# A top-2 router moved into another stage's pipeline, in 32 units on VectorE, and a query projection taken in pieces

### What does this kernel compute?

```python
def _L1_ffn_ref(hidden_states, router_w, router_b, expert_w, expert_b):
    ...                                  # T tokens h of width 256, E = 8, O = 256
    logits = (h @ router_w.T + router_b).reshape(T, O, E)
    probs = jax.nn.softmax(logits.astype(jnp.float32), axis=-1)
    w, sel = jax.lax.top_k(probs, TOP_K)
    w = w / jnp.sum(w, axis=-1, keepdims=True)
    c = jnp.zeros((T, E), dtype=h.dtype).at[t_idx, sel].add(w)
    expert_out = jnp.einsum('th,eoh->teo', h, expert_w) + expert_b[None, :, :]
    final = jnp.einsum('te,teo->to', c, expert_out)

def _L3_attn_ref(hidden_states, wq_a, ...):
    q = rms_norm(hidden_states @ wq_a, q_a_norm_w) @ wq_b
    ...                                  # compressed keys and values, rope on half of each head
    attn = softmax(query_states @ key_states.T * SOFTMAX_SCALE)
    return (attn @ value_states) @ wo
```

### Which lines change?

`slot_router_stage` is gone. Its work is cut into 32 units (8 token tiles times 4 groups of 64 outputs); each is two matmuls of 128x512 on TensorE into one bank of `gain` (PSUM), one exponential of 128x512 on ScalarE, and 15 passes on VectorE, most over 128x512, that stand between the entries of `delta_stage`; GpSimd takes no part. Two units run per key head, and the router's weights come in four loads. The scratch for the state update and a unit's logits share the bank, so `state_gain` waits until the unit has been taken out. Some constants become local to their stages, and the first chunk's decays are no longer loaded. In latent attention the first matmuls wait for their own weights alone, ScalarE loads one table ahead, the normalisation on GpSimd is one pass instead of two, and the queries of the next head pair are taken in four VectorE and two ScalarE pieces, one piece per step. The core of the diff:

```diff
-            sp.dma_start(wl[:, :, :], w_lat).then_inc(lat_loaded, 16)
+            sp.dma_start(wl[:, :, :], w_lat).then_inc(wl_loaded, 16)
...
-                    for t in range(2):
-                        ins = pool.tensor_scalar(probs[u % 4][:, t, :], probs[u % 4][:, t, :], rden[u % 4][:, t:t + 1], None, ALU.mult)
-                    ins.then_inc(scaled, 1)
+                    pool.tensor_tensor(probs[u % 4][:, :, :], probs[u % 4][:, :, :], rden[u % 4][:, :, None].broadcast_to([P, 2, SEQ]),
+                                       ALU.mult).then_inc(scaled, 1)
...
-            pe.wait_ge(lat_loaded, 64)
+            pe.wait_ge(wl_loaded, 16)
...
+            pe.wait_ge(lat_loaded, 48)
...
+            act.preload_act_table_set("natural_log_exp_and_others")
...
-                for n in project_slots(u):
-                    turn_queries(n)
+                for part in range(4):
+                    for n in project_slots(u - part):
+                        turn_queries(n, part)
...
-def slot_router_stage(nc, C, router_w, router_b, combine):
...
+RO = 64
+DVE_ROUTE = {e: i + 1 for i, e in enumerate(
+    ("taken", "largest", "less", "tied", "top", "below", "rest", "second", "total", "inverse", "both", "kept",
+     "weighted", "summed", "added"))}
...
+            def load_router(c):
+                if c:
+                    sp.wait_ge(r_pe, NT * c)
+                    dve_done(sp, NT * c - 1, "taken")
+                cols = slice(c * RO * NE, (c + 1) * RO * NE)
+                sp.dma_start(rw[:, :, :], router_w[:, :, cols]).then_inc(rw_in, 16)
+                sp.dma_start(rb[:, :], router_b[None, cols].broadcast_to([P, RO * NE])).then_inc(rw_in, 16)
...
+            def route(i):
+                if routing(i):
+                    pe.wait_ge(rw_in, 32 * (i // NT + 1))
+                    if i:
+                        dve_done(pe, i - 1, "taken")
+                    S_ready.wait(pe, i // 2 - 1 + i % 2, 2 if i % 2 else 3)
+                    t = i % NT
+                    for k in range(KD):
+                        ins = pe.matmul(gain[:, 1, :], C.xnT[:, k, t * P:(t + 1) * P], rw[:, k, :], start=(k == 0), stop=(k == KD - 1))
+                    ins.then_inc(r_pe, 1)
...
+                    unit = 2 * n + (c == 2)
+                    if c != 1 and routing(unit):
+                        dve_done(pe, unit, "taken")
...
                     chunk_output(n - 1, 2)
+                    route(2 * n)
                     turn(n, 0, 0)
...
                     invert_round(n, 1, 7)
+                    route(2 * n + 1)
                     turn_core(n - 1, 2)
...
+            def choose(i):
+                if routing(i):
+                    dve_done(act, i, "less")
+                    act.activation(p[:, :, :], p[:, :, :], ACT.Exp).then_inc(r_act, 1)
...
+            def route(i, event):
+                if not routing(i):
+                    return
+                c, t = i // NT, i % NT
+                if event == "taken":
+                    dve.wait_ge(r_pe, i + 1)
+                    dve.wait_ge(rw_in, 32 * (c + 1))
+                    if i:
+                        dve_done(dve, i - 1, "kept")
+                    ins = dve.tensor_tensor(p[:, :, :].rearrange("p o e -> p (o e)"), gain[:, 1, :], rb[:, :], ALU.add)
+                if event == "largest":
+                    dve_done(dve, i, "taken")
+                    if i:
+                        dve_done(dve, i - 1, "weighted")
+                    ins = dve.tensor_reduce(top[:, :], p[:, :, :], AX.X, ALU.max)
+                if event == "less":
+                    dve_done(dve, i, "largest")
+                    ins = dve.tensor_tensor(p[:, :, :], p[:, :, :], wide_out(top), ALU.subtract)
+                if event == "tied":
+                    dve.wait_ge(r_act, i + 1)
+                    bits = p[:, :, :].bitcast(I32)
+                    ins = dve.scalar_tensor_tensor(out=bits, in0=bits, scalar=-NE, in1=C.tie[:, None, :].broadcast_to([P, RO, NE]),
+                                                   op0=ALU.bitwise_and, op1=ALU.bitwise_or)
+                if event == "top":
+                    dve_done(dve, i, "tied")
+                    ins = dve.tensor_reduce(top[:, :], p[:, :, :], AX.X, ALU.max)
+                if event == "below":
+                    dve_done(dve, i, "top")
+                    if i:
+                        dve_done(dve, i - 1, "summed")
+                    ins = dve.tensor_tensor(keep[:, :, :], p[:, :, :], wide_out(top), ALU.is_lt)
+                if event == "rest":
+                    dve_done(dve, i, "below")
+                    ins = dve.tensor_tensor(keep[:, :, :], keep[:, :, :], p[:, :, :], ALU.mult)
+                if event == "second":
+                    dve_done(dve, i, "rest")
+                    ins = dve.tensor_reduce(second[:, :], keep[:, :, :], AX.X, ALU.max)
+                if event == "total":
+                    dve_done(dve, i, "second")
+                    ins = dve.tensor_tensor(top[:, :], top[:, :], second[:, :], ALU.add)
+                if event == "inverse":
+                    dve_done(dve, i, "total")
+                    ins = dve.reciprocal(top[:, :], top[:, :])
+                if event == "both":
+                    dve_done(dve, i, "second")
+                    ins = dve.tensor_tensor(keep[:, :, :], p[:, :, :], wide_out(second), ALU.is_ge)
+                if event == "kept":
+                    dve_done(dve, i, "both")
+                    ins = dve.tensor_tensor(keep[:, :, :], keep[:, :, :], p[:, :, :], ALU.mult)
+                if event == "weighted":
+                    dve_done(dve, i, "kept")
+                    ins = dve.tensor_tensor(keep[:, :, :], keep[:, :, :], wide_out(top), ALU.mult)
+                if event == "summed":
+                    dve_done(dve, i, "weighted")
+                    ins = dve.tensor_reduce(part[:, :], keep[:, :, :].rearrange("p o e -> p e o"), AX.X, ALU.add)
+                if event == "added":
+                    dve_done(dve, i, "summed")
+                    if c:
+                        ins = dve.tensor_tensor(combine[:, :, t], combine[:, :, t], part[:, :], ALU.add)
+                    else:
+                        ins = dve.tensor_copy(combine[:, :, t], part[:, :])
+                ins.then_inc(r_dve, 1)
...
+                even, odd, before = 2 * n, 2 * n + 1, 2 * n - 1
                 if pair == 0:
                     start_pair(n, 0)
                     add(n - 2, 3)
                     reduced(n - 1, 2)
+                    route(before, "both")
                     invert_round(n, 0, "PT1")
+                    route(before, "kept")
+                    route(before, "weighted")
                     convolve(n + 1, 0, 3)
+                    route(before, "summed")
+                    route(before, "added")
                     invert_round(n, 0, "PT2")
                     values(n - 1, 2)
                     convolve(n + 1, 0, 2)
...
                     convolve(n + 1, 0, 1)
                     invert_round(n, 0, "X4")
                     convolve(n + 1, 0, 0)
+                    route(even, "taken")
+                    route(even, "largest")
                     invert_round(n, 0, "X5")
+                    route(even, "less")
                     invert_round(n, 0, "XT6")
                     reduced(n - 1, 3)
+                    route(even, "tied")
+                    route(even, "top")
                     gate(n + 1, 0)
                     take_keys(n, 0, 0)
                     invert_round(n, 0, "X7")
                     values(n - 1, 3)
+                    route(even, "below")
+                    route(even, "rest")
                     convolve(n + 1, 2, 3)
                     invert_round(n, 0, "XT8")
                     convolve(n + 1, 2, 2)
+                    route(even, "second")
+                    route(even, "total")
+                    route(even, "inverse")
                     take_keys(n, 0, 1)
                     convolve(n + 1, 2, 1)
                     invert_round(n, 0, "X9")
                     convolve(n + 1, 2, 0)
+                    route(even, "both")
+                    route(even, "kept")
+                    route(even, "weighted")
+                    route(even, "summed")
+                    route(even, "added")
                     gate(n + 1, 1)
                     gate_z(n - 1, 0, 0)
                     gate_z(n - 1, 0, 1)
...
                     gate_core(n - 1, 2)
                     gate_core(n - 1, 3)
                     normed(n + 1, 0)
+                    route(odd, "taken")
+                    route(odd, "largest")
+                    route(odd, "less")
                     invert_round(n, 1, "XT8")
                     take_keys(n, 1, 1)
                     add(n - 1, 0)
                     normed(n + 1, 1)
+                    route(odd, "tied")
                     invert_round(n, 1, "X9")
                     add(n - 1, 1)
```

(61 more changed lines are left out.)

218 lines of the change are left out of this document (79 added, 139 removed).

### What did one profiled run look like?

The page is one execution under the profiler, slowest core; times in us unless marked ns, Lnnn a source line. Parts: engine busy times, 40 slices in busy tenths (PEclk is TensorE's granted clock), DMA queues, the critical chain, the costliest instruction groups (busy, mean ns, idle before and its releaser), DMA issues. The chain is left out here.

```text
span 3168.5 us, 69502 instructions
## 1 busy us (share of the span) xinstructions
PE 2663.8 (84%) x30086; PEld 1868.5 (59%) x30086; DVE 1752.5 (55%) x2543; ACT 982.9 (31%) x2031; POOL 1083.3 (34%) x835
## 2 busy tenths in 40 slices
PE   4789936999999999999999999784177884977998
PEld 2545513677777777777777777621164554864574
DVE  2512235666656666666666665379747516445633
ACT  2221013444344444434444433200000330114641
POOL 1222202545445445435444534235402220003740
PEclk9869967999999999999999999996588977998999
DMA  1332001000000000000000000100013002321001
GB/s 44 61 102 66 0 8 36 22 28 26 12 22 29 29 29 25 19 15 29 28 29 26 28 6 22 35 0 0 10 37 80 2 5 63 116 63 45 1 1 45
DMA packets 41377, 98.64 MB, mean 31 GB/s; under 512 B 9524, under 2 KB 21310, under 8 KB 38215
## 3 DMA queue, kind: packets, MB, share of 16 engines
q1 hardware_dynamic: 38616, 86.88, 9.0%
q0 software_dynamic: 1840, 6.29, 0.7%
q10 hardware_dynamic: 640, 1.32, 0.2%
HBM read 86.70 MB, written 7.77 MB: 30 GB/s over the span
## 5 line engine op out<-in xcount | busy, mean ns | idle before, releaser
L2174 PE MATMUL delta_side<-xnT,delta_w 128*128 128x512 f32 x512 | 255.2, 623 | 9.6 <-DMA delta_cw<-in_l_conv 7.6
L2633 DVE SCALAR_TENSOR_TENSOR delta_conv<-delta_pad,delta_cw,delta_conv 128x1024 f32<-128x1024 f32 x144 | 244.8, 1700 | 0.8
L2093 POOL TENSOR_TENSOR delta_decn<-delta_dec,delta_sbeta 128x512 f32<-128x512 f32 x32 | 48.2, 1506 | 456.6 <-ACT delta_dec L2507 456.6
L427 PE MATMUL f_gu<-xnT,f_w 128*128 128x512 f32 (+1 forms) x368 | 173.5, 617 | 24.9 <-DVE f_hid L496 13.5
L2110 POOL TENSOR_TENSOR delta_kqg<-delta_kkq,delta_eg 128x512 f32<-128x512 f32 x96 | 177.6, 1878 | 0.0
L2450 ACT ACTIVATE delta_pad<-delta_side 128x512 f32<-128x512 f32 x128 | 76.5, 599 | 245.0 <-PE delta_side L2174 245.0
L996 POOL TENSOR_SCALAR mla_probs<-mla_probs,mla_rden 128x256 f32<-128x256 f32 x128 | 119.7, 954 | 87.9 <-DVE mla_rden L1267 87.8
L1439 PE MATMUL slotx_y<-slotx_w,xnT 128*128 128x256 f32 x256 | 58.3, 392 | 100.6 <-DMA slotx_w<-in_l_we 100.6
L2174 PEld LDWEIGHTS delta_side<-xnT,delta_w 128*128 128x128 f32 x512 | 88.4, 191 | 91.2 <-issue 83.3
L486 DVE SCALAR_TENSOR_TENSOR f_sig<-f_sig,f_gu 128x512 f32<-128x512 f32 (+1 forms) x46 | 31.6, 686 | 197.7 <-ACT f_sig L454 197.7
L2687 DVE TENSOR_TENSOR delta_inv<-delta_inv,delta_ring 128x512 f32<-128x512 f32 x160 | 109.2, 683 | 57.1 <-PE delta_ring L2206 57.0
(11 more groups left out here) (431 smaller groups left out, 6495.1 us busy)
## 6 DMA issues: line engine op xcount, KB each, us to landing
delta_eg<-decay_rows SPq DMA_DIRECT2D x16, 1024.0 KB, 4.8
mix_w<-in_l_w SPq DMA_DIRECT2D x16, 768.0 KB, 5.0
delta_w<-in_l_win SPq DMA_DIRECT2D x16, 512.0 KB, 3.8
mix_w<-in_l_w SPq DMA_DIRECT2D x16, 384.0 KB, 5.4
delta_wz<-in_l_win SPq DMA_DIRECT2D x16, 256.0 KB, 5.3
delta_wo<-in_l_wout SPq DMA_DIRECT2D x16, 256.0 KB, 2.6
f_weight<-combine_rows_d POOLq DMA_DIRECT2D x5, 512.0 KB, 33.3
q_rows<-p_out SPq DMA_DIRECT2D x4, 512.0 KB, 2.6
```

The costliest lines, as they stand in the source:

```text
L427: ins = pe.matmul(gu[s % 2][0:n, g, :], w[:, j, k, g, 0:n], C.xnT[:, k, h * 512:(h + 1) * 512], start=(k == 0), stop=(k == KD - 1))
L2174: ins = pe.matmul(side[:, h, :], w[:, k, f, :], C.xnT[:, k, half(h)], start=(k == 0), stop=(k == KD - 1))
L2633: ins = dve.scalar_tensor_tensor(out=a, in0=p[:, :, tap:tap + SEQ], scalar=cw[:, f, tap:tap + 1], in1=a, op0=ALU.mult, op1=ALU.add)
```

### How long did it take before?

| | before |
| --- | --- |
| median of 3 runs | 3172.34 us (3171.44 to 3173.74) |
| profiled execution | 3170.21 us, its span 3168.5 us, granted clock 0.922 |
| TensorE (PE) busy | 2663.8 us, 84% |
| VectorE (DVE) busy | 1752.5 us, 55% |
| GpSimd (POOL) busy | 1083.3 us, 34% |
| ScalarE (ACT) busy | 982.9 us, 31% |

### Did it help?

Run time went down by 4.4%.

The changed kernel takes 3033.21 us (median of 4 executions, 3014.68 to 3047.91), the kernel before 3172.06 us (median of 4, 3171.44 to 3173.74): a ratio of 0.9558, 95% interval 0.95 to 0.9617. The profiled execution took 3040.98 us, its span is 3039.3 us, so it is one of the longer ones.

What follows compares the result with a forecast made beforehand. The prediction took TensorE to bound the delta rule, with the router stage alone on the path; it summed 3172 - 230 + 32 + 25 - 12 = 2987 us, with a range of 2945 to 3035 us.

Steps and rivals of the forecast that it cites:

- The prediction took 230: Between delta rule and experts: the router stage stands alone on the path, so about 230 us disappear.
- The router's cost inside the delta rule: Delta rule: the moved router work costs about 32 us of TensorE matmuls and about 25 us of late VectorE results.
- TensorE's matmuls, predicted 32 us: Delta rule: four 128x512 matmuls take 1.98 us, so the router's 64 add about 32 us.
- TensorE bounds the stage and pays for added work: Delta rule: TensorE is busy 196.9 of 200 us, so its extra work is paid in full, about 32 us.
- VectorE's results coming late, predicted 25 us: Delta rule: results TensorE waits for come late now and then, about 25 us in all.
- the passes fit into VectorE's idle time: Delta rule: 290 us of router passes fit into some 530 us of idle VectorE, which goes to some 85% busy.
- the estimate of 1 to 2 us per head: Delta rule: late VectorE results cost 1 to 2 us per key head, about 25 us.
- 290 us were forecast: Delta rule, VectorE: eleven 512-element passes and four smaller ones take about 9 us per unit, 290 us for 32 units.
- such a stretch: Delta rule: VectorE passes overlapping GpSimd can be longer; the same pass takes 4.50 us beside a GpSimd multiplication, against 2.29 us.
- Latent attention, predicted 12 us off: Latent attention: avoiding a 9.4 us wait for an unneeded load, loading the table ahead and the pieces save 12 us.
- The way to the other side: Delta rule: router passes delay inversion by 18 us in all 16 heads, adding 290 us, kernel about 3250; slower: chance 0.03.

### Why was the prediction right in direction and range, and 46 us too low?

**The main cause of the gain.** The router stage stood alone between the delta rule and the experts; in its 235.0 us VectorE was busy 194.9 us, TensorE 106.1 and ScalarE 15.3. With the router inside the delta rule the first expert matmul starts 3.7 us after the delta rule's end instead of 235.0 us: 231.3 us are gone. The prediction took 230. The kernel gained 139 us and not 231, since the router's work came back elsewhere.

**The main cause of the shortfall.** The router's cost inside the delta rule was taken as 57 us (32 for TensorE's matmuls and 25 for VectorE's lateness) and came out at 104.7 us: that stage grew from 1566.4 to 1671.1 us. Both terms were about half of what they are, and runs of each half alone show it. The median of 3033.21 us is inside the forecast range of 2945 to 3035 us by 2 us, and two of the four executions (3040.98 and 3047.91 us) are above it: that it fell inside is luck. The router's cost was 48 us too low, a loss of some 20 us lay in a stage that the sum left alone, and a gain in latent attention 10 us larger than forecast took part of this back.

- *TensorE's matmuls, predicted 32 us, measured 56.5.* The step that failed is the count: four records of 128x512 in 1.98 us were read as four matmuls, but a float32 matmul of the program leaves two records. The line of the router's own matmuls shows it afterwards: one unit is two matmuls in the program, four records, 1.99 us, and there are 32 units, 64 us in all. With the matmuls kept and 13 of the 15 passes left out the delta rule took 1622.9 us, 56.5 us more than before. That TensorE bounds the stage and pays for added work was right; what is missing from the 64 us fills a wait for a VectorE result that fell from 17.4 to 8.7 us. The Trainium skill states on its page "FP8 and Floating Point Precision", in "TensorE Precision Notes", that true FP32 takes four passes through the array. The trace shows no pass by itself, only two records and 0.99 us for the 512 columns of one matmul, so it neither confirms nor refutes the four.
- *VectorE's results coming late, predicted 25 us, measured 51.4.* With the passes kept and the matmuls left out the delta rule took 1617.8 us, 51.4 us more than before. That the passes fit into VectorE's idle time was right (busy share 84% in the steady part, 85% forecast). The failed step is the estimate of 1 to 2 us per head: a steady head lost 2.55 us (97.15 us in place of 94.60), and the first two heads and the last brought the other 18 us. TensorE waits at fixed places in every head, 18.7 us over the stage for the inverse and 12.0 us for its factors, where these two waits were 0.7 and 0.8 us before. The passes themselves were too small in the sum as well: 290 us were forecast (eleven passes over 512 elements in a unit and four small ones), 362 us were measured (twelve and three). Most took 0.69 us, but beside GpSimd two of them took 2.07 and 2.73 us in one unit of nearly every head; the prediction named such a stretch and gave it no price. In the head shown with the profile after, the stretched router pass (2.06 us), and behind it a pass of the stage's own that took 2.65 us, and never over 1.23 us before or with the router's matmuls alone, stand ahead of the inverse for which TensorE then waits 1.04 us. How much of the 51.4 us is this stretch and how much the strict order alone no run separates. The last head adds more than its share, since no next head's projections are left to fill TensorE's time; there the changed kernel's trace shows router passes ahead of results that TensorE waits for:

```profile
2108.77 0.68 DVE L2674 TENSOR_TENSOR delta_R<-delta_vv,delta_gain 128x512 f32<-128x512 f32 x1
...
2109.50 1.97 PE L2267 MATMUL delta_value<-delta_R,delta_inv 64*64 64x128 f32 x16 [2.78 <-DVE delta_R L2674]
...
2111.54 1.07 DVE L2769 TENSOR_REDUCE delta_part<-delta_keep 128x8 f32<-128x512 f32 x1
...
2113.46 2.08 PE L2282 MATMUL delta_gain<-delta_v,delta_kd 64*128 64x128 f32 x16 [1.99 <-DVE delta_v L2680]
```

  TensorE waited 2.78 and 1.99 us there, and its next blocks took about 2 us, with a granted clock of 0.68 from 2108 to 2112 us and 0.50, which is 1.2 GHz, from 2112 to 2116, where such a block took 1.0 to 1.2 us at the full clock. From the last convolution pass to the end the delta rule takes 159.9 us, before 143.7.

**Latent attention, predicted 12 us off, measured 22.4.** The mechanism was right and the size was not. Of it 10.7 us lie ahead of the first scores (41.4 us before, 30.7 after); 6.1 of these are the shorter wait for the first weights (9.38 us before, 3.32 after), and the rest was not taken apart. The other 11.7 us lie in the loop over the heads (166.1 us before, 154.4 after), where TensorE's idle time is gone: it was busy 154.3 of 166.0 us there before and 149.8 of 151.0 after. The query pieces and the single normalising pass both act there, and no run has one of them alone. The prediction started from a wait of 9.4 us for the weights and so left little to the loop. With the old stage put back it took 207.6 us again.

**A stage that nobody edited.** In the profiled execution the mixture stage of layer 2 took 215.9 us instead of 195.0, since TensorE's granted clock fell to half and rose again once in each of seven groups of its loop, which then took 13.69 us instead of 10.39. Nothing in the diff points at it. With a pause that makes TensorE idle 2.10 us instead of 1.01 ahead of the first group, the changed kernel's stage took 198.0 us and the kernel 3016.64 us. That fits the 17 us between that time and the median of 3033.21, and the scatter: 8 us with the pause, 33 us without. It is not proof, since each has four executions, not known to be from one chip, and on the chip of the pauses the kernel before alone ranged over 47 us.

**The way to the other side**, to a slower kernel, was that the passes would hold up the inversion in every head by their whole 18 us, stretched by GpSimd, for 290 us in all. They held it up in every head, but by about 2.6 us and not 18. They were stretched too, three- and fourfold, but two of the 30 passes of a head and not all.

The sum with the measured terms: 3172 - 231 + 105 - 22 - 4 = 3020 us without the mixture's loss, and 3041 us with its 21 us, next to the profiled execution's 3040.98 us, from whose own stretches the terms are taken. The 4 us lie ahead of the delta rule, where other traces differ by as much: 477.3 to 481.1 us with the change, 480.3 and 482.1 without. So they are not shown to come from an edit.

### What carries over to other kernels?

A stage that stands alone and is bound by one engine is worth moving into a pipeline that another engine bounds: here 231 us were taken off for 105 us put on. Price it twice, by the bounding engine's added work (counted from records of the very same operation, with the program's matmuls beside the number of records) and by the lateness of the filling engine; with VectorE at 84% in strict order the lateness (51 us) cost nearly as much as the work (56 us). Read the mean and the longest of a pass beside its median: here the median of 0.69 us hid that nearly half of two kinds took three to four times as long. And look at the times of unedited stages in a kernel whose clock is granted: here a loop ran at another clock with 1 us more or less of idle time ahead of it, so a difference of some tens of us needs a trace of each side before it is put down to an edit.

### What did the runs show of the hardware that was not expected?

- TensorE's clock can fall and rise once per pass through a loop, in step with it, for seven groups and then stop: the granted clock of 15 us windows was 0.73 to 0.77, and then 1.00 with the same instructions. The loop has one idle time of 0.9 us per group in either state; in the slow groups the clock is at its lower level, 1.2 GHz (granted 0.50 from 2547 to 2553 us), in the matmuls behind it. In the state at full clock the same idle time did not bring it down, except in one group of 12.06 us in the kernel before and one or two in the kernels with a pause.
- The Trainium skill describes on the page "TensorE: Matmul & The Clock Gate", in "A second HAM failure mode: psum-queue depth-cycling", a kernel whose TensorE idles briefly between groups and whose clock goes back and forth. The trace agrees with that in the slow groups; that the same loop also runs at the full clock in nearly all of its groups, with the same idle time in each, is what these runs add.
- Some VectorE passes stretch beside GpSimd and some do not. Two router passes over 128x512 took 2.07 and 2.73 us while GpSimd multiplied two inputs of 128x1024, and 0.69 us without it; a reduction over one input of 128x512 took 0.69 us beside the same multiplication.
- One GpSimd multiplication of 128x512 by a broadcast factor took 1.04 us in the median, two of 128x256 by a column 0.93 us each: joining them saved 0.8 us per step.
